# Three accumulation tables in one tensor for the scatter of layer zero

## What was changed

The two tables become three slices of one tensor. The index of a row already holds the offset of its table: tile t has k * `PART_ROWS` added for k = t % 3, once, ahead of the loop. A scatter waits for the third scatter before it. Three tables are zeroed, loaded and summed. To make room, the squares of the normalization keep two chunks and not four, and the index columns of layer zero are freed after it. In the stage after the loop the update of `x` moves from GpSimd to VectorE, and the squares are taken a group earlier.

```diff
-PARTS = 2
+PARTS = 3
+PART_ROWS = NP + P
...
-        parts = [nc.dram_tensor(f"part{k}", [NP + P, F], F32).ap() for k in range(PARTS)]
+        parts_tab = nc.dram_tensor("parts_tab", [PARTS * PART_ROWS, F], F32).ap()
+        parts = [parts_tab[k * PART_ROWS:(k + 1) * PART_ROWS, :] for k in range(PARTS)]
...
-                self.sq = sb(c, f"sq_{turn}", [P, J, F])
+                self.sq = sb(c, f"sq_{turn}", [P, 2, J // 3, F])
...
+                if c >= 2:
+                    act.wait_ge(var_ready, self.chunks_before + c - 1)
...
+                    for k in range(PARTS):
+                        step(dve.tensor_scalar(srcf_at[:, k:TILES:PARTS], srcf[:, k:TILES:PARTS], float(k * PART_ROWS),
+                                               None, ALU.add))
...
-                            dve.tensor_tensor(row_at[:, b, :], ndup[:, 1, :], srcf[:, tiles], ALU.add).then_inc(at_ready, 1)
+                            dve.tensor_tensor(row_at[:, b, :], ndup[:, 1, :], srcf_at[:, tiles], ALU.add).then_inc(at_ready, 1)
...
                                 pool.indirect_dma_start(
-                                    parts[k % PARTS][:, :], bass.IndirectOffsetOnAxis(ap=row_at[:, b, k:k + 1], axis=0),
+                                    parts_tab[:, :], bass.IndirectOffsetOnAxis(ap=row_at[:, b, k:k + 1], axis=0),
                                     total[:, b, k, :], None, compute_op=ALU.add).then_inc(slot_done[b][k], 16)
...
+        early.close()
...
+            sums.append(sb(ph, "sum2", [P, J, F])[:, :, :])
...
                 def _(pool):
-                    def update(g):
-                        cols = slice(g * JG, (g + 1) * JG)
-                        pool.wait_ge(upd_ready, g + 1)
-                        pool.tensor_tensor(x_nm[:, cols, :], x_nm[:, cols, :], upd[:, g % 3, :, :],
-                                           ALU.add).then_inc(x_updated, 1)
...
                         pool.tensor_tensor(agg[:, g % 3, :, :], sums[0][:, cols, :], sums[1][:, cols, :],
+                                           ALU.add).then_inc(pair_added, 1)
+                        pool.wait_ge(pair_added, g + 1)
+                        pool.tensor_tensor(agg[:, g % 3, :, :], agg[:, g % 3, :, :], sums[2][:, cols, :],
                                            ALU.add).then_inc(agg_ready, 1)
-                        if g >= 2:
-                            update(g - 2)
...
                 def _(dve):
+                    def update(g):
+                        cols = slice(g * JG, (g + 1) * JG)
+                        dve.wait_ge(upd_ready, g + 1)
+                        dve.tensor_tensor(x_nm[:, cols, :], x_nm[:, cols, :], upd[:, g % 3, :, :],
+                                          ALU.add).then_inc(x_updated, 1)
...
+                        update(g)
                         for c, end in enumerate(ends[:-1]):
-                            if g == end + 1:
+                            if g + 1 == end:
                                 dve.wait_ge(x_updated, end)
                                 norm.center(dve, c)
-                            if g == end + 2:
+                            if g == end + 1:
                                 norm.variance(dve, c)
```

More of the change, by code:

```diff
@@ L98, in gnn_kernel @@
         acc_t = sb(ctx, "acc_t", [P, NP])
-        srcf = sb(ctx, "srcf", [P, TILES])
         dstf = sb(ctx, "dstf", [P, TILES + K])
-        src_lo = sb(ctx, "src_lo", [P, TILES + K], BF16)
-        src_hi = sb(ctx, "src_hi", [P, TILES + K], BF16)
-        spare = sb(ctx, "spare", [P, TILES])
         dinv = sb(ctx, "dinv", [P, J])
@@ L115, in gnn_kernel @@
         spare_row = sb(ctx, "spare_row", [P, 1])
-        earlier = sb(ctx, "earlier", [P, P])
         zero_t = sb(ctx, "zero_t", [P, P])
@@ L175, in variance @@
                 dve.wait_ge(squared, self.chunks_before + c + 1)
-                self.small(dve, dve.tensor_reduce(st[:, 2, cc], self.sq[:, cc, :], AX_X, ALU.add))
+                width = cc.stop - cc.start
+                self.small(dve, dve.tensor_reduce(st[:, 2, cc], self.sq[:, c % 2, 0:width, :], AX_X, ALU.add))
                 dve.tensor_scalar(st[:, 3, cc], st[:, 2, cc], 1.0 / F, EPS, ALU.mult, ALU.add).then_inc(var_ready, 1)
@@ L197, in square @@
                 act.wait_ge(centered, self.chunks_before + c + 1)
-                nc.scalar.activation(self.sq[:, cc, :], h_nm[:, cc, :], ACT.Square).then_inc(squared, 1)
+                if c >= 2:
+                    act.wait_ge(var_ready, self.chunks_before + c - 1)
+                nc.scalar.activation(self.sq[:, c % 2, 0:cc.stop - cc.start, :], h_nm[:, cc, :],
+                                     ACT.Square).then_inc(squared, 1)
             def root(self, act, c):
@@ L214, in store @@
                 sp.wait_ge(table_stored, 16 * CHUNKS * (stored_before + 1))
+        early = ExitStack()
+        srcf = sb(early, "srcf", [P, TILES])
+        srcf_at = sb(early, "srcf_at", [P, TILES])
+        src_lo = sb(early, "src_lo", [P, TILES + K], BF16)
+        src_hi = sb(early, "src_hi", [P, TILES + K], BF16)
+        spare = sb(early, "spare", [P, TILES])
+        earlier = sb(early, "earlier", [P, P])
         with ExitStack() as ph:
@@ L676, in gnn_kernel @@
             ends = (7, 14, 20, GROUPS)
-            sums = [acc_t[:, k * J * F:(k + 1) * J * F].rearrange("p (j f) -> p j f", f=F) for k in range(PARTS)]
+            sums = [acc_t[:, k * J * F:(k + 1) * J * F].rearrange("p (j f) -> p j f", f=F) for k in range(2)]
+            sums.append(sb(ph, "sum2", [P, J, F])[:, :, :])
             norm = Norm(ph, 1, smalls_before=5 * CHUNKS, bounds=[0] + [e * JG for e in ends])
@@ L687, in gnn_kernel @@
             ps_ab = psum(ph, "ps_ab", [P, AB, 2, 4 * F])
-            agg_ready, agg_turned, agg_t_ready, out_ready, upd_ready, x_updated = (
-                sem(f"n0_{n}") for n in ("agg_ready", "agg_turned", "agg_t_ready", "out_ready", "upd_ready", "x_updated"))
+            pair_added, agg_ready, agg_turned, agg_t_ready, out_ready, upd_ready, x_updated = (
+                sem(f"n0_{n}") for n in ("pair_added", "agg_ready", "agg_turned", "agg_t_ready", "out_ready", "upd_ready", "x_updated"))
             turned, turned_copied, ab_done, ab_copied = (
@@ L725, in _ @@
                         pool.tensor_tensor(agg[:, g % 3, :, :], sums[0][:, cols, :], sums[1][:, cols, :],
+                                           ALU.add).then_inc(pair_added, 1)
+                        pool.wait_ge(pair_added, g + 1)
+                        pool.tensor_tensor(agg[:, g % 3, :, :], agg[:, g % 3, :, :], sums[2][:, cols, :],
                                            ALU.add).then_inc(agg_ready, 1)
-                        if g >= 2:
-                            update(g - 2)
-                    update(GROUPS - 2)
-                    update(GROUPS - 1)
                 @block.vector
                 def _(dve):
+                    def update(g):
[3 more added lines that the diff above has]
+                                          ALU.add).then_inc(x_updated, 1)
                     for g in range(GROUPS):
@@ L835, in _ @@
                         for c, end in enumerate(ends[:-1]):
-                            if t == end + 2:
+                            if t == end + 1:
                                 norm.square(act, c)
@@ L839, in _ @@
                                 norm.root(act, c)
-                        if t == GROUPS + 1:
+                        if t == GROUPS:
                             norm.square(act, CHUNKS - 1)
```

## The program it belongs to

```python
def _L0_gnn_ref(x, r, W, edge_index, edge_type):
    h_j = x[edge_index[1]]
    msg = h_j @ W
    norm = _edge_norm(edge_index, N_ENT)          # 1/sqrt(deg) of both ends
    msg = msg * norm[:, None]
    return jax.ops.segment_sum(msg, edge_index[0], num_segments=N_ENT)
...
edge_index = jnp.stack([src, dst])
h = jnp.maximum(_layernorm(x, axis=-1), 0.0)
x = x + _L0_gnn_ref(h, L0_gnn_r, L0_gnn_W, edge_index, edge_type_200)
h = jnp.maximum(_layernorm(x, axis=-1), 0.0)
x = x + _L1_gnn_ref(...)
```

## Where the time went without the edit

| what | value |
|---|---|
| time, median of 3 (lowest, highest) | 10491.45 us (10488.84, 10494.59) |
| the profiled execution: time, span | 10494.6 us, 10492.8 us |
| GpSimd (POOL) busy | 7489.8 us, 71% |
| TensorE (PE) busy | 5872.1 us, 56% |
| scatters of layer zero: busy, idle just before them | 2585.3 us, 1172.9 us |
| first and last start of a scatter | 441.5 us, 3763.7 us |
| first gather of layer one | 3881.52 us |

### One profiled run, no edit

How to read it: one execution, slowest core, us unless ns; L and a number is a source line. 1 busy time by engine, 2 the same in 40 slices (tenths; PEclk the granted TensorE clock), 3 DMA queues, 4 the chain that set the end, 5 groups by cost and what they waited for, 6 DMA issues and landing times. The chain is left out here.

```text
span 10492.8 us, 125271 instructions
## 1 busy us (share of the span) xinstructions
PE 5872.1 (56%) x34164; PEld 5377.4 (51%) x34165; DVE 3273.7 (31%) x5018; ACT 566.7 (5%) x1060; POOL 7489.8 (71%) x6808
## 2 busy tenths in 40 slices
PE   8655555555555558888888843333333533333334
PEld 5455555555555548888778733333333433333334
DVE  7633333333333334333333331111111211111111
ACT  0000000000000010000000110000000100000000
POOL 0277777777777757777777667777777377777776
PEclk9855555555555567777777766555555566556655
DMA  1133333333333342222222111111111111111111
GB/s 48 19 19 19 18 19 19 18 19 19 19 18 18 19 68 44 43 43 43 43 43 43 32 32 26 26 26 27 26 26 26 27 27 27 26 26 26 26 27 34
DMA packets 671521, 303.55 MB, mean 29 GB/s; under 512 B 580273, under 2 KB 584219, under 8 KB 671211
## 3 DMA queue, kind: packets, MB, share of 16 engines
q0 software_dynamic: 399360, 218.53, 17.9%
q1 hardware_dynamic: 270663, 83.75, 3.5%
q10 hardware_dynamic: 1444, 0.62, 0.0%
HBM read 220.48 MB, written 81.91 MB: 29 GB/s over the span
## 5 line engine op out<-in xcount | busy, mean ns | idle before, releaser
L862 POOL DMA_INDIRECT h_rows<-h_tab,idx x3328 | 3179.2, 955 | 1157.5 <-issue 936.1
L664 POOL DMA_INDIRECT part<-total,row_at x1664 | 2585.3, 1554 | 1172.9 <-issue 725.9
L1414 PE MATMUL ps_seg<-hot,h_rows 128*64 128x128 f32 x6656 | 1497.3, 419 | 2586.4 <-DMA h_rows<-h_tab,idx 2505.8
L1414 PEld LDWEIGHTS ps_seg<-hot,h_rows 128*64 128x64 f32 x6656 | 1353.0, 226 | 2718.5 <-issue 1948.9
L862 POOL DMA_INDIRECT a_rows<-a_tab,idx x1664 | 1589.8, 955 | 536.4 <-issue 506.6
L1343 DVE TENSOR_TENSOR acc_t<-acc_t,ps_seg 64x128 f32 x416 | 116.5, 280 | 2903.3 <-PE ps_seg L1414 2903.3
L576 PE MATMUL ps_dst<-identb,relb 128*128 128x128 bf16 x1672 | 216.4, 311 | 1365.5 <-DVE relb L512 1365.5
L576 PEld LDWEIGHTS ps_dst<-identb,relb 128*128 128x128 bf16 x1672 | 161.6, 141 | 1401.6 <-DVE relb L512 1398.6
L1034 PE MATMUL ps_seg<-hot,act_rows 128*65 128x128 f32 x3328 | 666.4, 383 | 320.5 <-ACT act_rows L1107 320.1
L1034 PEld LDWEIGHTS ps_seg<-hot,act_rows 128*65 128x65 f32 x3328 | 598.8, 205 | 345.3 <-issue 340.8
L592 PE MATMUL ps_tot<-msg,same 128*128 128x64 f32 x3328 | 647.3, 376 | 99.0 <-issue 99.0
(11 more groups left out here) (172 smaller groups left out, 6089.9 us busy)
## 6 DMA issues: line engine op xcount, KB each, us to landing
h_rows<-h_tab,idx POOLq DMA_INDIRECT x3328
edge<-edge_t SPq DMA_DIRECT2D x208, 132.0 KB
part<-total,row_at POOLq DMA_INDIRECT x1664, 3.2
a_rows<-a_tab,idx POOLq DMA_INDIRECT x1664
idx<-src_steps SPq DMA_DIRECT2D x624, 4.0 KB, 1.5
part<-acc_t SPq DMA_DIRECT2D x2, 3360.0 KB
u_win<-u_tab SPq DMA_DIRECT2D x208, 32.0 KB
b_win<-b_tab SPq DMA_DIRECT2D x208, 32.0 KB, 2.2
```

Source lines behind the costliest of these rows:

```text
L664: pool.indirect_dma_start(parts[k % PARTS][:, :], bass.IndirectOffsetOnAxis(ap=row_at[:, b, k:k + 1], axis=0), total[:, b, k, :], None, co ...
L862: pool.indirect_dma_start(dest[:, r, k, :], None, table[:, :], bass.IndirectOffsetOnAxis(ap=idx[:, r, k:k + 1], axis=0)).then_inc(landed[r ...
L1414: last = pe.matmul(ps_seg[0:F, b, 0, :], rows_of[:, r, k, :], hot[:, b, k, :], start=(k == 0), stop=(k == K - 1))
```

## Timing with the edit

Faster: a run takes 2.1% less time than it did.

The kernel takes 10268.1 us, the median of four executions (10266.04 to 10270.9), against 10491.92 us before: a ratio of 0.9786, with a 95% interval of 0.9774 to 0.9799.

What follows compares the result with a forecast made beforehand. The prediction took layer zero's edge loop to be bound by GpSimd issuing 1664 scatters one after the other. It summed 10491 - 238 + 11 to about 10265 us and forecast 10268 us, range 10225 to 10330.

Steps and rivals of the forecast that it cites:

- What sets the cadence: Layer zero's edge loop: the longer alternating gap (0.5 to 0.7 us) is the wait for the scatter two before.
- The floor: GpSimd's scatter issues: 1.553 us plus a 0.30 us gap gives 1.855 us a scatter, saving 238 us over the loop.
- The chain that makes a step's sums: Edge loop: row indices and sums, made one step ahead, have some microseconds to spare in a step of 14.8 us.
- The additions: Stage after the loop and preparation: third table's load 8 us, new index operations about 3 us, 11 us in the sum.
- exchange of equals: Stage after the loop: 26 further GpSimd additions of 0.70 us replace 26 updates that move to mostly idle VectorE.
- The other side: Edge loop: DMA engines' rate for accumulating rows sets the gap; cadence stays 2.00 us, about 10515 us; slower had 0.04.

## Afterwards

### Why the prediction was right in its mechanism, and which sizes were off

**What sets the cadence.** GpSimd issues the 1664 scatters one after the other, and its idle time ahead of them alternated between 0.30 us and some 0.5 to 0.7 us. The prediction read the longer gap as the wait for the landing of the scatter two before, and 0.30 us as the floor of the issuing engine. This held and is the main cause of the gain: with a third table GpSimd no longer waits for a landing, and the scatters take 3089.4 us instead of 3322.2 us. Kernels with four distances of the wait show it; with n scatters in flight a scatter waits for the landing of the n-th one before it:

| scatters in flight | tables | us from one start to the next | time |
|---|---|---|---|
| 1 | three in one tensor | 3.950 | 13757.5 us |
| 2 | two tensors (before) | 1.998 | 10491.92 us |
| 2 | three in one tensor | 1.995 | 10495.01 us |
| 3 | three in one tensor (the change) | 1.858 | 10268.1 us |
| 4 | four tensors, two of them loaded and summed behind the loop | 1.859 | 10261.94 us |

The third column is the cadence. Two numbers carry the table: a release time of 3.950 us, and an issue with its gap of 1.858 us. With n scatters in flight the cadence is near the greater of 3.950 / n and 1.858: 3.95, 1.98, and from three on 1.858, because 3.950 / 3 = 1.32. One more table thus took 0.14 us from each of the 1663 intervals between two starts, 232.8 us in all. How the tables lie in memory has no part in it: three tables in one tensor with the old wait gain nothing, and four separate tensors, each scatter waiting for the fourth before it, gain it all.

The Trainium skill, page "DMA: Bandwidth & Descriptors", section "Anatomy of one DMA — SWDGE (gpsimd) path", gives a DMA issued from GpSimd a fixed cost of about 2.0 us, most of it the wait for the write's receipt, with little for making descriptors, and 1 us for each 436 KB; for the 32 KB of a scatter that is 2.08 us, an estimate. By it, two scatters in flight would already have been enough, because half of 2.08 us is less than the 1.858 us of an issue with its gap. The trace differs: 3.2 us to the landing, of which 1.553 us are the issue itself and 1.65 us what follows it, and 3.950 us until an issue that waits for it starts. The measurement decides.

**The floor.** The prediction took the time from one start to the next to be 1.855 us, an issue and a gap of 0.30 us, and the saving to be 238 us. It is 1.858 us and 232.8 us, since the mean of the short gaps is 503.5 / 1653 = 0.305 us. The forecast saving was 5 us too large.

**The chain that makes a step's sums.** Sums and row indices of a step of eight scatters are made while the scatters of the step before are issued. The prediction took this chain to have some microseconds to spare in a step of 14.8 us, and it has. The timeline of ScalarE after the change shows the copies of the sums:

```profile
2026.62 0.60 ACT L650 ACTIVATE total<-ps_tot 128x512 f32<-128x512 f32 x1 [8.88 <-PE ps_tot L603]
...
2042.78 0.60 ACT L650 ACTIVATE total<-ps_tot 128x512 f32<-128x512 f32 x1 [13.65 <-PE ps_tot L603]
```

They are ready at 2027.22 and 2043.38 us. The steps that use them start to scatter at 2033.22 and 2048.08 us, so 6.0 and 4.7 us are left. The windows of these two steps (stretch, length, busy time of PE, PEld, DVE, ACT and POOL, granted clock, DMA share, GB/s) have the clock:

```profile
2020.00:2034.90 14.90, 6.72 (x58) 6.35 (x58) 5.63 (x9) 1.19 (x2) 12.42 (x8) 0.73 0.33 20
2034.90:2049.70 14.80, 10.22 (x58) 9.80 (x58) 5.61 (x8) 1.19 (x2) 12.42 (x8) 0.50 0.33 20
```

The second step ran at a granted clock of 0.50, that is 1.2 GHz, so even at the lower level the chain does not bind there. In the whole loop the profile puts no wait of a scatter down to these copies.

**The additions.** The stage behind the scatters loads the tables, sums them and updates `x`. The prediction added 11 us for it and for the preparation: 8 us for the load of the third table and 3 us for the index operations, and counted the third addition on GpSimd and the move of the update to VectorE as an exchange of equals. This step was mis-sized, and its exchange of equals is not what the traces show. The first addition of the tables comes 24.76 us after the start of the last scatter (3557.05 - 3532.29), against 20.54 us before (3784.22 - 3763.68), so the load costs 4.2 us, and the stage as a whole grew by only 2.4 us. The new order in this stage (the update on VectorE, centering and squares earlier) gives time back: with three tables and the old order the stage took 129.3 us, 11.5 us more than before the change, at nearly the same mean clock (0.68 and 0.69). With the new order it took 120.2 us at 0.76, and how much of the 9.1 us between them the clock gave is open. Before the change, the updates on GpSimd stood still for 27.4 us in all ahead of their turn, mostly for their input; on VectorE it is 0.9 us. The preparation cost 1.4 us, not 3. Preparation, stage and the rest (0.4 us) together added 1.4 + 2.4 + 0.4 = 4.2 us, not 11.

So the forecast of 10268 us hits the 10268.1 us in part by luck: in the profiled executions the saving was 5 us smaller than predicted and the additions 7 us smaller, and the two errors nearly cancel. The terms also add up to 10491 - 238 + 11 = 10264 us, and the forecast stood 4 us above that without a term for it.

**The other side.** The prediction's way to a slower time was that 2.00 us is the rate at which the DMA engines take accumulating rows. The runs rule it out: with three and with four in flight they take one each 1.86 us, and the landing time stays at 3.2 us.

### What to carry to other kernels

Where an engine issues transfers that must not overlap in one buffer, divide the release time (from the start of an issue to the start of the issue that waits for it) by the time of an issue with its plain gap, and round up: here 3.950 / 1.858 = 2.1, so three buffers, and two are nearly but not quite enough. The gap that alternated between a constant and a longer, varying value was here a wait for the buffer, although the profile called it "issue"; a run that changes only the distance of the wait tells, and one with a single transfer in flight measures the release time directly. If the additional buffer adds work behind the loop, look for an engine that idles there, as VectorE did here (44.05 us busy of 117.8 us before the change).

### What the runs showed of the hardware

The profile calls an idle time "issue" when it sees no releaser, and with two in flight it did so for 725.9 us of gaps, of which 725.9 - 503.5 = 222.4 us went away with the third table. With three tables and the old distance of the wait they were back (727.0 us), so they were waits for a landing. The bar of a scatter ends long before its data has arrived: 1.553 us against 3.2 us. The Trainium skill says so in "Perfetto Trace Analysis", section "DMA Instruction — SWDGE (GPSIMD)": the end that the profiler reports is that of descriptor generation, not of the movement; the trace agrees.

Neither the issue (1.553 or 1.554 us) nor the median landing (3.2 us) changed between one and four accumulating scatters in flight, and the busy share of the DMA engines in the scatter stretch rose only from 0.31 to 0.33 when the cadence went from 2.00 to 1.858 us.

Three scatters in flight over two tables were not tried: two of them would add into one table at the same time. The Trainium skill, "DMA: Bandwidth & Descriptors", section "Rules for kernel authors", says that another write that lands between the read and the write of an accumulating DMA is lost; no run here shows that. What the floor of 0.30 us between two issues consists of stays open; the gathers of layer one show the same 0.30 us.
